# Three-branch latent attention: the nope rows projected two steps ahead into one staging tile, and spread over the heads' slots by DMAs

## The edit

The projections of the nope rows of `k1` and `qt` are both made two steps ahead into one bank of PSUM, that of `kw` a little later in the same step, ahead of `kw_project`. ScalarE copies the first two to a staging tile `nope` with one instruction of 512 columns, the third with one of 256. SyncE then issues 12 DMAs in each step, from 32 partitions of `nope` to rows 64 to 95 of a head's slot. The copies of VectorE for `qt` and `kw` and the four of ScalarE for `k1` are gone, as are the second copy of the latents (`nk`) and its load. The transposes of the keys write the other bank of `pj`, and no longer wait for the copies of the queries. Before the loop the same is done for the first two steps.

```diff
-        nk = sb("a_nk", [P, 2, T], F32R)
+        nope = sb("nope", [P, 3, T])
...
@@ sync
+                def spread_kq(b, g):
+                    sp.wait_ge(s["kqn_copied"], step(b, g) + 1)
+                    for i in range(HG):
+                        sp.dma_start(k1[g % 2][ROPE:D, i, :], nope[i * NOPE:(i + 1) * NOPE, 0, :]).then_inc(s["kn_in"], 16)
+                    for i in range(HG):
+                        sp.dma_start(qt[g % 2][ROPE:D, i, :], nope[i * NOPE:(i + 1) * NOPE, 1, :]).then_inc(s["qn_in"], 16)
+                def spread_kw(b, g):
+                    sp.wait_ge(s["kwn_copied"], step(b, g) + 1)
+                    for i in range(HG):
+                        sp.dma_start(kw[g % 2][ROPE:D, i, :], nope[i * NOPE:(i + 1) * NOPE, 2, :]).then_inc(s["kwn_in"], 16)
                 def body(b, first, last):
                     for g in range(G):
...
+                        spread_kq(*m)
+                        if g == 1 and not last:
+                            sp.wait_ge(s["pq"], step(b, G - 1) * NT + NT)
+                            load_latents(b + 1)
+                        sp.wait_ge(s["vbd_ready"], step(b, g) + 1)
+                        load_sel(*m)
+                        spread_kw(*m)
+                        if g == 1 and not last:
+                            sp.wait_ge(s["pkw"], step(b, G - 1) * NT + NT)
+                            load_tokens(b + 1)
                             sp.wait_ge(s["kr_copied"], b * 2 + 2)
-                            load_seq(b + 1)
...
+                            load_rope_keys(b + 1)
@@ tensor
                     if t == 0:
+                        if not opening(b, g):
+                            pe.wait_ge(s["qt_ready"], step(b, g) * 2)
+                    else:
                         pe.wait_ge(s["kt_ready"], (step(b, g) + 1) * 2)
-                    else:
-                        pe.wait_ge(s["kn_rows"], (step(b, g) + 1) * HG)
                     project(wq, nt, g, t).then_inc(s["pq"], 1)
-                def k_nope(b, g):
...
-                    plain(sc[:, 1, 0:T], 1, nk, g).then_inc(s["kn_ps"], 1)
+                def kq_nope(b, g):
+                    plain(sc[:, 1, 0:T], 1, nt, g)
+                    plain(sc[:, 1, T:2 * T], 0, nt, g).then_inc(s["kqn_ps"], 1)
+                def kw_nope(b, g, bank, at):
...
+                    plain(sc[:, bank, at:at + T], 2, xt, g).then_inc(s["kwn_ps"], 1)
-                def transposes(x):
+                def transposes(x, bank):
...
-                    plain(pj[:, 1, 0:T], 0, nk, g).then_inc(s["qn_ps"], 1)
...
-                    plain(pj[:, 1, 0:T], 2, xt, g).then_inc(s["kwn_ps"], 1)
...
                         if ahead:
                             pe.wait_ge(s["exp_done"], (step(b, g) + 1) * EXPS + 2 * HG)
-                            k_nope(*m)
+                            kq_nope(*m)
...
                         if ahead:
+                            pe.wait_ge(s["exp_done"], (step(b, g) + 2) * EXPS)
+                            kw_nope(*m, 0, T)
                             kw_project(*m)
@@ scalar
-                def latent_rows(b, g):
-                    act.wait_ge(s["kn_ps"], step(b, g) + 1)
-                    for i in range(HG):
-                        nc.scalar.copy(k1[g % 2][ROPE:D, i, :], sc[i * NOPE:(i + 1) * NOPE, 1, 0:T]).then_inc(s["kn_copied"], 1)
+                def kq_nope_out(b, g):
+                    act.wait_ge(s["kqn_ps"], step(b, g) + 1)
...
+                    nc.scalar.copy(nope[:, 0:2, :].rearrange("p j c -> p (j c)"), sc[:, 1, :]).then_inc(s["kqn_copied"], 1)
+                def kw_nope_out(b, g, bank, at):
+                    act.wait_ge(s["kwn_ps"], step(b, g) + 1)
...
+                    nc.scalar.copy(nope[:, 2, :], sc[:, bank, at:at + T]).then_inc(s["kwn_copied"], 1)
@@ vector
-                def q_plain_rows(b, g):
-                    dve.wait_ge(s["qn_ps"], step(b, g) + 1)
-                    for i in range(HG):
-                        nc.vector.tensor_copy(qt[g % 2][ROPE:D, i, :], pj[i * NOPE:(i + 1) * NOPE, 1, 0:T]).then_inc(s["qn_rows"], 1)
-                def kw_plain_rows(b, g):
-                    dve.wait_ge(s["kwn_ps"], step(b, g) + 1)
-                    for i in range(HG):
-                        nc.vector.tensor_copy(kw[g % 2][ROPE:D, i, :], pj[i * NOPE:(i + 1) * NOPE, 1, 0:T]).then_inc(s["kn_rows"], 1)
                 def q_cast(b, g):
                     dve.wait_ge(s["qt_ready"], step(b, g) * 2 + 2)
-                    dve.wait_ge(s["qn_rows"], step(b, g) * HG + HG)
+                    dve.wait_ge(s["qn_in"], (step(b, g) + 1) * HG * 16)
...
                 def kw_cast(b, g):
                     dve.wait_ge(s["kt_ready"], step(b, g) * 2 + 4)
-                    dve.wait_ge(s["kn_rows"], (step(b, g) + 2) * HG)
+                    dve.wait_ge(s["kwn_in"], (step(b, g) + 1) * HG * 16)
```

More of the change, by code:

```diff
@@ L868, in attend @@
         sel_bank = [x[:, :, :].rearrange("p a c -> p (a c)") for x in (av, dn)]
-        names = ("sk_ps sk_used sk_nope sv_done sk_tok skT_ps skt_done mtok_zero rows_set xt_in nt_in nk_in kr_in res_in out_done "
-                 "pq pkw kn_ps trq_ps trk_ps qn_ps kwn_ps mx_ps mT_ps sc_ps s2_ps av_ps av2_ps op_ps "
-                 "rq rk q_copied k_copied q_add k_add kn_copied kr_copied k1b_ready ksb_ready qb_ready kwb_ready qt_ready kt_ready qn_rows kn_rows mrow "
+        names = ("sk_ps sk_used sk_nope sv_done sk_tok skT_ps skt_done mtok_zero rows_set xt_in nt_in kr_in res_in out_done "
+                 "pq pkw trq_ps trk_ps kqn_ps kwn_ps kqn_copied kwn_copied kn_in qn_in kwn_in mx_ps mT_ps sc_ps s2_ps av_ps av2_ps op_ps "
+                 "rq rk q_copied k_copied q_add k_add kr_copied k1b_ready ksb_ready qb_ready kwb_ready qt_ready kt_ready mrow "
                  "max_op exp_done masked vbd_ready g_ready log2 rec2 log13 rec13 n13 n2 att13 att_ready out_ready gate pgate").split()
@@ L892, in step, with opening @@
             return b * G + g
+        def opening(b, g):
+            return isinstance(b, int) and b == 0 and g == 0
         spread = {"start": (0, 1), "q": (2,), "k": (3, 4), "qt": (5, 6, 7), "kt": (8, 9), "next q": (10, 11),
@@ L910, in load_latents, with load_tokens, load_rope_keys @@
                     sp.dma_start(nt[:, :, :].bitcast(F32), nt_d[b]).then_inc(s["nt_in"], 16)
-                def load_plain_latents(b):
-                    sp.dma_start(nk[:, :, :].bitcast(F32), nt_d[b]).then_inc(s["nk_in"], 16)
-                def load_seq(b):
+                def load_tokens(b):
                     sp.dma_start(xt[:, :, :].bitcast(F32), xt_d[b]).then_inc(s["xt_in"], 16)
+                def load_rope_keys(b):
                     sp.dma_start(krt[:, :], kr_d[b]).then_inc(s["kr_in"], 16)
@@ L924, in load_sel @@
                         sp.dma_start(vc[par][i * KEEP:(i + 1) * KEEP, :], vs_d[b][:, at:at + VH]).then_inc(vc_in[par], 16)
+                def spread_kq(b, g):
[8 more added lines that the diff above has]
+                        sp.dma_start(kw[g % 2][ROPE:D, i, :], nope[i * NOPE:(i + 1) * NOPE, 2, :]).then_inc(s["kwn_in"], 16)
                 def body(b, first, last):
                     for g in range(G):
-                        n = nxt(b, g)
+                        m = nxt(b, g, 2)
                         if g == 1:
@@ L933, in body @@
                             sp.dma_start(res[:, :, :], res_v[bass.ds(b, 1)].rearrange("b p t c -> p (b t) c")).then_inc(s["res_in"], 16)
[L934 to L943, removed]
-                            sp.wait_ge(s["kr_copied"], b * 2 + 2)
-                            load_seq(b + 1)
[L946 to L950, removed]
+                        if last and g >= 2:
+                            continue
+                        spread_kq(*m)
[8 more added lines that the diff above has]
+                            load_tokens(b + 1)
+                            sp.wait_ge(s["kr_copied"], b * 2 + 2)
+                            load_rope_keys(b + 1)
                 def store_selected(u):
@@ L961, in _ @@
                 load_latents(0)
-                load_plain_latents(0)
-                load_seq(0)
+                load_tokens(0)
+                load_rope_keys(0)
                 store_selected(0)
@@ L968, in _ @@
                 load_sel(0, 0)
+                spread_kq(0, 0)
                 for u in range(1, NS * G):
                     store_selected(u)
+                    if u == 2:
+                        spread_kw(0, 0)
+                    if u == 7:
+                        spread_kq(0, 1)
+                    if u == 9:
+                        spread_kw(0, 1)
                 for n in range(RING):
@@ L997, in q_project @@
                     if t == 0:
+                        if not opening(b, g):
+                            pe.wait_ge(s["qt_ready"], step(b, g) * 2)
+                    else:
                         pe.wait_ge(s["kt_ready"], (step(b, g) + 1) * 2)
-                    else:
```

(84 more changed lines are left out.)

## The computation

```python
# shapes: x [16, 256, 128]; 16 heads; nope width 32, rope width 64, v width 32
def attention(x, ...):                       # called on layernorm(x)
    nq   = rms(x @ w_cq, g_qnorm)
    q    = concat([heads(nq @ w_dq_nope), rope(heads(nq @ w_dq_rope))])      # 32 + 64 rows a head
    ckv  = rms(x @ w_ckv, g_kvnorm)
    k1   = concat([heads(ckv @ w_dk_nope), rope(x @ w_krope) / 16])          # rope part shared by the heads
    v1   = heads(ckv @ w_dv)
    sel  = x at the 32 tokens with the largest x @ w_imp
    ks   = concat([heads(sel @ w_selk)[..., :32], rope(heads(sel @ w_selk)[..., 32:])]); vs = heads(sel @ w_selv)
    kw   = concat([heads(x @ w_wink)[..., :32], rope(heads(x @ w_wink)[..., 32:])]);     vw = heads(x @ w_winv)
    a1, a2, a3 = attn(q, k1, v1, causal), attn(q, ks, vs), attn(q, kw, vw, causal)
    g    = softmax(mean_t(x @ w_gate))
    return (g[0]*a1 + g[1]*a2 + g[2]*a3) @ w_proj
# out = x + attention(layernorm(x)) + mixture_of_experts(layernorm(x))
```

## The kernel as it stood

| what | value |
|---|---|
| time, median of 3 runs | 1584.72 us (1580.77 to 1585.4) |
| profiled execution: its own time, and its span | no time of its own is recorded; span 1579.6 us |
| PE busy in the span | 1499.8 us (95%) |
| DVE busy | 1259.8 us (80%) |
| ACT busy | 921.5 us (58%) |
| POOL busy | 603.1 us (38%) |
| PE, DVE, ACT busy from 500 to 1550 us | 1022.98, 912.01, 684.02 of 1050 us |
| granted clock of TensorE from 500 to 1550 us | 1.00 |

### Profiler output for the unedited kernel

One profiled execution on the slowest core, in us unless ns is written; L12 is line 12 of the kernel. 1 busy time (PEld: TensorE's weight loads), 2 busy tenths in 40 slices (PEclk: granted clock), 3 DMA queues, 4 the chain that ended last, 5 costly groups with the idle time before them and its releaser, 6 DMA issues.

```text
span 1579.6 us, 42212 instructions
## 1 busy us (share of the span) xinstructions
PE 1499.8 (95%) x13034; PEld 1190.4 (75%) x13034; DVE 1259.8 (80%) x4401; ACT 921.5 (58%) x2313; POOL 603.1 (38%) x1000
## 2 busy tenths in 40 slices
PE   4999999999789999999999999999999999999997
PEld 3888888888467777777777777777777777777775
DVE  5675657666778898888888898888888898888883
ACT  4444434443556666666656666666656666666664
POOL 4100000002444455444545454444544454444543
PEclk8999999999999999999999999999999999999999
DMA  5401111010310101010100101010000101010000
GB/s 172 97 25 44 43 44 40 28 38 7 106 41 20 26 12 33 3 32 6 30 17 18 29 6 33 3 32 8 28 17 18 32 5 32 3 32 10 27 11 5
DMA packets 78637, 47.92 MB, mean 30 GB/s; under 512 B 26096, under 2 KB 71664, under 8 KB 78576
## 3 DMA queue, kind: packets, MB, share of 16 engines
q1 hardware_dynamic: 78576, 47.20, 10.8%
HBM read 29.34 MB, written 17.83 MB: 30 GB/s over the span
## 4 chain that ended last, share of the span: by engine, by line
PE 42%; DVE 16%; ACT 11%; issue 5%; POOL 0%; DMA 0%; ACTq 0%; DVEq 0%; POOLq 0%
PE pj L984 7%; PE dn L1134 6%; PE av L1134 6%; ACT qt L1306 5%; DVE qt L1426 5%; DVE kw L1431 5%; PE sc L1107 5%; PE mx L1057 3%; DVE kwb L1421 3%; PE sc L1115 2%; PE sc L1108 2%; PE mx L1150 2%; PE mx L1062 2%; DVE qb L1421 2%; PE mx L1058 2%
## 5 line engine op out<-in xcount | busy, mean ns | idle before, releaser
L1626 POOL TENSOR_SCALAR_AFFINE_SELECT prob<-prob 128x256 f32<-128x256 f32 x512 | 229.6, 472 | 436.2 <-ACT prob L1311 436.2
L1464 DVE CUSTOM_DVE_ANT_0 junk<-mx,const 128x128 bf16<-128x128 f32 (+1 forms) x1024 | 303.4, 353 | 28.6 <-PE mx L1058 27.8
L1311 ACT ACTIVATE prob<-sc 128x384 f32<-128x384 f32 x512 | 235.3, 485 | 106.0 <-PE sc L1108 102.6
L715 PE MATMUL ph<-xhl,w 128*128 128x512 f32 x864 | 225.3, 410 | 8.9 <-DVE hid L545 8.6
L1306 ACT COPY qt<-mx 32x256 f32<-32x256 f32 x256 | 92.8, 363 | 196.7 <-PE mx L1093 191.9
L400 ACT ACTIVATE silu<-ph 128x512 f32<-128x512 f32 x144 | 85.2, 597 | 199.5 <-PE ph L715 199.4
L715 PEld LDWEIGHTS ph<-xhl,w 128*128 128x128 f32 x864 | 161.1, 193 | 47.0 <-DVE hid L545 11.8
L1107 PE MATMUL sc<-qt,k 128*128 128x256 f32 x512 | 164.6, 403 | 16.1 <-ACT prob L1311 14.5
L545 DVE TENSOR_TENSOR hid<-ph,silu 128x512 f32<-128x512 f32 x144 | 97.0, 689 | 85.6 <-ACT silu L400 84.3
L1618 POOL TENSOR_TENSOR tok_k<-rcos_k,rsin_k 128x256 f32<-128x256 f32 x128 | 118.3, 945 | 115.2 <-DVE rsin_k L1407 115.2
L1107 PE MATMUL sc<-qt,kw 128*128 128x256 f32 x512 | 156.7, 388 | 0.0
(11 more groups left out here) (189 smaller groups left out, 3407.1 us busy)
## 6 DMA issues: line engine op xcount, KB each, us to landing
xt_d<-xhl SPq DMA_DIRECT2D x16, 256.0 KB, 2.5
nt_d<-nhl SPq DMA_DIRECT2D x16, 256.0 KB, 2.5
a_nt<-nt_d SPq DMA_DIRECT2D x16, 256.0 KB, 2.7
a_nk<-nt_d SPq DMA_DIRECT2D x16, 256.0 KB, 2.6
a_xt<-xt_d SPq DMA_DIRECT2D x16, 256.0 KB, 2.7
vc<-vs_d SPq DMA_DIRECT2D x256, 4.0 KB, 1.5
ks_d<-s_kt SPq DMA_DIRECT2D x16, 192.0 KB, 2.4
ks<-ks_d SPq DMA_DIRECT2D x64, 48.0 KB, 1.8
```

Of the source, the lines that this page charges most:

```text
L715: last = nc.tensor.matmul(ph[:, 2 * c + j, :], w[wi], x[xi], start=(n == 0), stop=(n == 2))
L1311: nc.scalar.activation(prob[g % 2][:, i, j, :], sc[:, j, 0:TQ], ACT.Exp, scale=SCALE).then_inc(s["exp_done"], 1)
L1464: nc.vector.tensor_tensor_reduce(out=junk[:, n, 0:width], in0=bank[:, at:at + width], in1=cst("mask")[:, T - width:T], scale=1.0, scalar=- ...
L1626: ins = nc.gpsimd.affine_select(out=at[j], in_=at[j], compare_op=ALU.is_ge, fill=0.0, base=0, pattern=[[0, 2], [1, P]], channel_multiplier=-1)
```

## On the chip

The kernel needs nearly the same time, 0.19% more.

| what | before | after |
|---|---|---|
| time, median of 12 runs | 1583.78 us (1579.9 to 1585.5) | 1586.33 us (1583.01 to 1590.54) |
| ratio after to before | | 1.0019, 95% interval 1.001 to 1.0028 |
| profiled execution: its time, its span | none recorded, 1579.6 us | 1589.29 us, 1587.6 us |
| VectorE busy | 1259.8 us | 1043.0 us |
| ScalarE busy | 921.5 us | 882.7 us |

The account below looks back on a forecast made before the run. Two arms bound a step: VectorE's copies and casts, and TensorE with ScalarE. About 0.9 us gained less 0.72 us returned leaves about 0.2 us, times 62 steps 12 us: 1573 us, 8 times in 10 between 1556 and 1590.

Parts of the forecast that it names:

- the sum: Per step: about 0.9 us gained at the matmul opening the maxima, less 0.72 us, leaves about 0.2; 62 steps, 12 us.
- the DMAs lie off the path: SyncE's small DMAs, twelve more taking about 5.6 us of a step, were claimed not to set the step's length.
- The gain at that matmul about 0.9 us: Matmul opening the maxima: without VectorE's eight copies it could start some 1.1 us earlier; TensorE limits that to about 0.9.
- Two projections return in the second half for 0.72 us: Second half of the step, where TensorE has no idle time: two projections cost 2 × 0.36 = 0.72 us.
- Times 62 steps, 12 us: Whole loop: about 0.2 us left as gain in each step, over 62 steps, saves 12 us.
- Only the DMAs of kw have a near reader, with 2 us to spare: SyncE's queue in a step: of twelve more DMAs only those of `kw` are read soon, with an estimated 2 us spare.
- The way to the other side: `kw` DMAs queue behind eight others and loads, landing 1 us late, less 0.2 gained: about 1632 us; slower had 0.16.

## Looking back

### Why the prediction was wrong

I forecast 1573 us and faster; measured were 1586.33 us and 1.0019 of the time before. The main cause is a term that the sum put at nothing without a word: **the opening**, the part before the loop. There the changed kernel sends the nope rows of the first two steps to their slots by 24 small DMAs, with no step in between to hide their way. With these transfers left out the kernel took 1574.48 us, 0.9953 of before; with them it stands at 1.0019. That is 10.5 us, more than the 7.4 us that the rest of the change brings. I had written that the DMAs lie off the path; in the opening they are on it. The two profiles lie further apart than the medians (spans of 1587.6 and 1571.1 us), and 9 us of that lie between ScalarE's first copy of nope rows and the transposes that end the opening: 39.2 to 40.4 us in three profiles with the DMAs, 31.3 us without any transfer and 32.4 us in the kernel before. The part behind it is 4.7 us shorter too without them, 3.6 of it in one step of 20.96 us whose cause stays open. The way can be read in the changed kernel, first on VectorE, then in SyncE's queue (both from the timeline), then in the waits of 395 to 446 us (total, times, longest), and last in the chain of waits:

```profile
405.95 0.42 DVE L1568 TENSOR_TENSOR s_kcos<-dn,const 128x256 f32<-128x256 f32 x1 [0.67 <-PE dn L1215]
...
414.09 0.69 DVE L1459 COPY k<-a_krt 64x1024 f32<-64x1024 f32 x1 [6.08 <-DMA k<-nope]
```

```profile
408.44 1.81 SPq L906 DMA_DIRECT2D vc<-vs_d  x4
410.30 2.51 SPq L912 DMA_DIRECT2D k<-nope  x4
412.85 2.50 SPq L914 DMA_DIRECT2D qt<-nope  x4
415.39 0.58 SPq L950 DMA_DIRECT2D vs_d<-s_vtok  x1
```

```profile
ACT s_ktok L1375 <- DMA vs_d<-s_vtok: 7.3, 1, 7.3
```

```profile
410.30 0.60 SPq L912
...
415.39 2.31 DMA vs_d<-s_vtok
```

ScalarE's copy of the rows to the staging tile had started at 405.5 us. SyncE, which first waited for a store to land and then issued loads, sent the first rows at 410.30; VectorE stood 6.08 us until 414.09. The store of selected values at 415.39 queued behind eight DMAs, and ScalarE stood 7.3 us for it, for it reuses the buffer of that store. So the issuing of the eight, 5.05 us, stands in the chain of waits, where the kernel before has no SyncE between 400 and 436 us. TensorE stood too, and its granted clock went from 1.00 in 410 to 415 us, where it was busy 1.36 of 5 us, to 0.58 in 415 to 420 us and 0.74 in 420 to 425 us, a mix of its two levels of 2.4 and 1.2 GHz; the kernel before had 1.00 there. But it had been at 0.53 in 395 to 400 us and 0.79 in 400 to 405 us already, before any of these DMAs, so not all of the low clock is theirs, and no run parts clock from wait. Copies by ScalarE and then VectorE in place of the DMAs did not help (1587.43 us, 1.0021): there TensorE stood 2.38 us at one place until the copies had read its bank of PSUM. That it costs by whichever way because the rows are needed at once is argued from these two runs, not shown.

**"The gain at that matmul about 0.9 us."** The matmul that opens the maxima was to start so much earlier. Nearly right: from 9.30 to 8.48 us into the step, 0.82 us, in two steps of four. In the step with g = 1 it was 0.62 us, with g = 2, where the DMAs are late, 0.58. That VectorE's copies were on the path was right as well. With the copies alone left out and all else as before, the kernel took 1551.23 us, 32.7 us less.

**"Two projections return in the second half for 0.72 us."** Right in kind and nearly in size: they stand in the chain with 0.36 us each, and the stretch from that matmul to the end of the step grew from 8.14 to 8.71 us, 0.57, in the step with g = 1 from 7.99 to 8.71, the full 0.72. The step went from 17.43 to 17.19, 0.24 us, as the sum had it (0.2). What the sum did not say is that most of the copies' 32.7 us went into this move: with both projections in the early half a step without copies takes 16.74 us, 0.45 less. There the queries' projection runs in a wait for ScalarE. With it left out and matmuls of the same number and sizes put into that wait, the kernel was 24 us shorter (1562.53 us, 0.9867 of before).

**"Times 62 steps, 12 us."** Too many. The 0.25 us came in two steps of four. In the step with g = 1 the output projection makes TensorE's early half longer (without the copies the matmul that opens the maxima comes 10.55 us into it, against 8.76 in the others), so the copies had been nearly hidden there: leaving them out brought 0.13 us. The two moved projections gave that matmul 0.62 us and took 0.72 behind it, and the step grew by 0.1 us. The step with g = 2 gained nothing, for the reason that follows. Together that is 6 us and not 12.

**"Only the DMAs of kw have a near reader, with 2 us to spare."** This is the other step that failed. I took the 0.47 us that one of the small loads takes to issue; one of these of 32 KB takes 0.59 us, so twelve hold SyncE 7.3 us of a step and not 5.6. In the steps with g = 2, where the load of the latents comes between, `kw` landed after the cast could have started and the step kept its 17.45 us. With these four DMAs ahead of the five loads the step took 17.19 us and the kernel 1581.19 us (0.9979). Part of this may not be the order: with only the opening changed that step took 17.32 and 17.34 us, which no run explains. The way to the other side that I named was thus real, at some 0.25 us in one step of four instead of 0.8 us in every one. (0.8 us in 62 steps on top of 1584.72 us would be 1634 us, not the 1632 that I wrote.)

The Trainium skill, DMA: Bandwidth & Descriptors, Rules for kernel authors, says that below 64 KB one pays mostly overhead, and that the wait on a DMA should come late so that its fixed cost overlaps. The trace agrees: 32 KB took 1.8 us to land, the latents of 256 KB 2.7 us, and the DMAs cost nothing where a step lay between issue and reader, and most where none did.

### What to carry to other kernels

- Work moved "ahead" is free only where its engine has a hole. Find for each moved piece the wait it used to fill and the wait it will fill; a projection in a wait for ScalarE cost nothing, the same one half a step later 0.36 us in each step.
- Price the part before the loop by itself. This pipeline got a longer way and paid for it where it fills, 10.5 us by the timed runs, and its DMAs stood in one queue with all others.
- A queue with twelve more entries has to be walked in order, with the measured issue time of that form, up to the entry with the nearest reader.

### What the runs showed of the hardware

- A DMA from 32 partitions of 1 KB each to another part of on-chip memory took 0.59 us to issue on SyncE (median of 256) and 1.8 us from issue to landing; a load of 4 KB issued in 0.42 to 0.47 us.
- Matmuls behind a wait cost more than the wait: the first pair of scores stands in the chain with 0.65 to 0.70 us after a wait and with 0.43 without one. Of the 0.70 us that a step gained when VectorE's eight copies were left out, 0.16 are of this kind. The Trainium skill, Trainium Kernel Development and Optimization, Performance Expectations, calls matmul busy time a bad metric for how close a kernel is to roofline, because matmuls are pipelined. The trace agrees in so far as TensorE was 95% busy here, and 32.7 us came out by work taken from VectorE alone.
- VectorE's cast of `kw`, 96 x 1024 to bf16, took 865 ns on average before and 691 ns after the change (both 500 to 1550 us), and 690 ns with VectorE's copies left out and nothing else changed, where it starts at another moment; the cast of `qt` took 684 and 690 ns. No run was made to find what slows it.
